# Softmax denominators as extra columns of V, with the division in query rows

### What does this kernel compute?

```python
x = x + self_attn(layernorm(x))        # causal, window of 64 keys
x = x + cross_attn(layernorm(x), ctx)  # 77 keys, mask weight -100, biases
x = x + ffn(layernorm(x))              # sigmoid(xr @ W_r) * (relu(xk @ W_k)**2 @ W_v)
# attention, for each head:
#   probs = softmax(scores);  ctx = probs @ v;  out = concat(heads) @ Wo
# xr, xk mix each row with the row before it
```

### What does the change do?

V's padded heads (32 columns each) now hold, for two heads at a time, 16 columns of values and two columns of ones (columns 16 and 17), so that the matmul with V also gives the denominators; the second set of matmuls goes. All four sequences are collected in one `sums` tile of two banks. When a half of the attention is complete, ScalarE copies `sums` to SBUF (`raw`), eight TensorE transposes put it back into `sums` with the queries as rows, VectorE takes the reciprocals of 64 columns and makes two products into `att`, four transposes turn `att` into `proj[1]`, and ScalarE copies it to `attT`. `project_out` and its place on the engines move accordingly; on VectorE the input's moments now come before the residual sum of the tail. The core of the diff:

```diff
+        raw = sb("raw", [P, 2, QB, T])
+        den_inv = sb("den_inv", [P, 2, QB, H // 2])
+        att = sb("att", [P, QB, H, DH])
...
-        sums = [stack.enter_context(nc.psum_tensor(f"sums{n}", [P, 4, T], F32)) for n in range(2)]
+        sums = stack.enter_context(nc.psum_tensor("sums", [P, 2, QB, T], F32))
...
+            def take_sums(dst, done, done_value, turned, q, ready):
+                act.wait_ge(done, done_value)
+                if later(q):
+                    act.wait_ge(turned, q)
+                nc.scalar.activation(dst[:, :, :, :].rearrange("p a b t -> p (a b t)"),
+                                     sums[:, :, :, :].rearrange("p a b t -> p (a b t)"), ACT.Copy).then_inc(ready, 1)
+
+            def take_turned(dst, made, used, q, ready):
+                act.wait_ge(made, q + 1)
+                if later(q):
+                    act.wait_ge(used, q)
+                nc.scalar.activation(dst[:, :, :].rearrange("p b t -> p (b t)"), proj[1][:, :], ACT.Copy)\
+                    .then_inc(ready, 1)
...
# ScalarE's order
                 if body:
-                    for k in range(4):
+                    for k in range(2):
+                        exp_self(k)
+                if tail:
+                    take_turned(cattT, cattT_made, co_made, t, cattT_ready)
+                if body:
+                    for k in range(2, 4):
                         exp_self(k)
...
                     high_part(q_parts, proj[1][:, :], q_made, q_stored, 32, q_hi, n)
+                if body:
+                    take_sums(raw, pv_done, 8 * s + 8, raw_turned, s, raw_ready)
+                if head:
                     mid_part(q_parts, q_rest, q_left, q_mid, n)
                 if back:
                     exp_cross(0)
+                if body:
+                    take_turned(attT, attT_made, o_made, s, attT_ready)
...
                     mid_part(cq_parts, cq_rest, cq_left, cq_mid, s)
+                if back:
+                    take_sums(craw, cpv_done, 8 * u + 8, craw_turned, u, craw_ready)
...
# VectorE
-            def normalize(b, q, pv, inv, inv_ready, att, ready, used):
...
-                nc.vector.reciprocal(inv[:, b % 2, :], sums[b % 2][:, 1, :]).then_inc(inv_ready, 1)
...
-                nc.vector.tensor_tensor(att[:, b, :], sums[b % 2][:, 0, :], inv[:, b % 2, :], ALU.mult)\
-                    .then_inc(ready, 1)
+            def normalize(q, turned, inv, inv_ready, dst, ready, dst_turned):
+
+                dve.wait_ge(turned, q + 1)
...
+                den = sums[:, :, :, :].rearrange("p a b (i c) -> p a (b i) c", i=4)
+                nc.vector.reciprocal(inv[:, :, :, :].rearrange("p a b (i j) -> p a (b i) j", j=2),
+                                     den[:, :, :, 16:18]).then_inc(inv_ready, 1)
+                dve.wait_ge(inv_ready, q + 1)
...
+                for a in range(2):
+                    nc.vector.tensor_tensor(dst[:, :, :, :].rearrange("p b (i j a) d -> p a (b i) j d", j=2, a=2)[:, a],
+                                            den[:, a, :, 0:16].rearrange("p n (j d) -> p n j d", j=2),
+                                            inv[:, a].rearrange("p b (i j) -> p (b i) j", j=2).unsqueeze(3)
+                                            .to_broadcast([P, 4 * QB, 2, DH]), ALU.mult).then_inc(ready, 1)
...
+                if tail:
+                    normalize(t, craw_turned, cden_inv, cden_ready, catt, catt_ready, cattT_made)
+                if head:
+                    dve.wait_ge(x_loaded, 16 * n + 16)
+                    moments_of(0, x_in, n)
                 if tail:
                     dve.wait_ge(co_made, t + 1)
                     dve.wait_ge(x1b_ready, t + 1)
...
                 if body:
-                    normalize_self(3)
-
+                    normalize(s, raw_turned, den_inv, den_ready, att, att_ready, attT_made)
+                if head:
+                    spread(v_heads, proj[0], P, v_made, pv_done, v_ready, n)
...
# TensorE
                 for a in range(2):
                     for g in range(4):
-                        nc.tensor.matmul(dst[32 * g:32 * g + 32, 0, :], values[:, b, 4 * g + 2 * j + a, :],
...
+                        last = nc.tensor.matmul(sums[32 * g:32 * g + 32, a, b, :], values[:, b, 4 * g + 2 * j + a, :],
+                                                probs_in[:, g, a, :], start=(j == 0), stop=(j == 1),
+                                                tile_position=(0, 32 * g))
+                last.then_inc(done, 1)
+
+            def turn_sums(src, ready, q, turned):
+                pe.wait_ge(ready, q + 1)
                 for a in range(2):
-                    for g in range(4):
-
-                        last = nc.tensor.matmul(dst[32 * g:32 * g + 32, 1, :], head_ones[:, 2 * j + a, :],
...
+                    for b in range(QB):
+                        last = nc.tensor.transpose(sums[:, a, b, :], src[:, a, b, :], ident[:, :])
+                last.then_inc(turned, 1)
+
+            def turn_att(src, ready, q, made):
+                pe.wait_ge(ready, 2 * q + 2)
+                for b in range(QB):
+                    last = nc.tensor.transpose(proj[1][:, T * b:T * b + T],
+                                               src[:, b].rearrange("p h d -> p (h d)"), ident[:, :])
+                last.then_inc(made, 1)
...
                 def attend_self(k):
-                    if k >= 4 and k % 2 == 0:
-                        pe.wait_ge(att_ready, 4 * s + k // 2 - 1)
+                    if k == 0 and tail:
+                        pe.wait_ge(catt_ready, 2 * t + 2)
...
                 def attend_cross(k):
-                    if k >= 4 and k % 2 == 0:
-                        pe.wait_ge(catt_ready, 4 * u + k // 2 - 1)
+                    if k == 0 and body:
+                        pe.wait_ge(att_ready, 2 * s + 2)
...
                 if tail:
+                    turn_sums(craw, craw_ready, t, craw_turned)
+                if body:
+                    pe.wait_ge(shift_in, 64 * s + 64)
+                    self_scores(0)
+                    self_scores(1)
+                if tail:
...
-                    project_out(cattT, CO, catt_ready, t, proj[1], co_made)
-                if body:
-                    pe.wait_ge(shift_in, 64 * s + 64)
-                    self_scores(0)
-                    self_scores(1)
+                    turn_att(catt, catt_ready, t, cattT_made)
+                if body:
                     self_scores(2)
+                if tail:
+                    project_out(cattT, CO, cattT_ready, t, proj[1], co_made)
...
                     attend_self(7)
-
-                if body:
...
-                    project_out(attT, SO, att_ready, s, proj[1], o_made)
...
+                if body:
+                    turn_sums(raw, raw_ready, s, raw_turned)
...
                     cross_scores(0)
+                if body:
...
+                    turn_att(att, att_ready, s, attT_made)
+                if back:
                     cross_scores(1)
+                if body:
+                    project_out(attT, SO, attT_ready, s, proj[1], o_made)
```

More of the change, by code:

```diff
@@ L85, in decoder_layer @@
         pick_lo = sb("pick_lo", [P, 2, HALF], BF16)
-        head_ones = sb("head_ones", [P, 4, 32])
         one = sb("one", [P, P])
@@ L125, in decoder_layer @@
         probs = sb("probs", [P, 3, 4, 2, T])
-        den_inv = sb("den_inv", [P, 2, T])
+        raw = sb("raw", [P, 2, QB, T])
+        den_inv = sb("den_inv", [P, 2, QB, H // 2])
+        att = sb("att", [P, QB, H, DH])
         attT = sb("attT", [P, QB, T])
@@ L146, in decoder_layer @@
         cprobs = sb("cprobs", [P, 2, 4, 2, T])
-        cden_inv = sb("cden_inv", [P, 2, T])
+        craw = sb("craw", [P, 2, QB, T])
+        cden_inv = sb("cden_inv", [P, 2, QB, H // 2])
+        catt = sb("catt", [P, QB, H, DH])
         cattT = sb("cattT", [P, QB, T])
@@ L219, in decoder_layer @@
         pv_done = sem("pv_done")
+        raw_ready = sem("raw_ready")
+        raw_turned = sem("raw_turned")
         den_ready = sem("den_ready")
         att_ready = sem("att_ready")
+        attT_made = sem("attT_made")
+        attT_ready = sem("attT_ready")
         o_made = sem("o_made")
@@ L258, in decoder_layer @@
         cpv_done = sem("cpv_done")
+        craw_ready = sem("craw_ready")
+        craw_turned = sem("craw_turned")
         cden_ready = sem("cden_ready")
         catt_ready = sem("catt_ready")
+        cattT_made = sem("cattT_made")
+        cattT_ready = sem("cattT_ready")
         co_made = sem("co_made")
@@ L440, in _ @@
                 nc.gpsimd.memset(zeros, 0.0).then_inc(pad_zeros, 1)
+            pool.wait_ge(pad_zeros, 4)
+            for heads in (v_heads, cv_heads):
+                for j in range(2):
+                    nc.gpsimd.memset(heads[:, :, :, :].rearrange("p b (i j a) c -> p (b i) j a c", j=2, a=2)
+                                     [:, :, j, :, 16 + j:17 + j], 1.0).then_inc(pad_zeros, 1)
```

(83 more changed lines are left out.)

### What does the profiler show before the change?

One profiled execution on the slowest core, in us unless ns is written; L12 is line 12 of the kernel. 1 busy time (PEld: TensorE's weight loads), 2 busy tenths in 40 slices (PEclk: granted clock), 3 DMA queues, 4 the chain that ended last, 5 costly groups with the idle time before them and its releaser, 6 DMA issues.

```text
span 1090.4 us, 33918 instructions
## 1 busy us (share of the span) xinstructions
PE 861.6 (79%) x13841; PEld 607.6 (56%) x13967; DVE 680.5 (62%) x1540; ACT 422.2 (39%) x600; POOL 194.7 (18%) x176
## 2 busy tenths in 40 slices
PE   2376788888888888889888887988888888888564
PEld 1243465656665555656565565656656565656443
DVE  6534567676676667677675667666676667665523
ACT  1031344434444344434343443434444344432322
POOL 4401111212120212112020211211121211111101
PEclk9986899999999999989897999999999999988857
DMA  1515353444444353534334353443444353530300
GB/s 40 102 28 120 79 122 80 101 95 88 94 84 90 79 127 78 129 78 96 71 79 90 78 129 78 97 91 64 93 107 92 77 129 78 129 67 15 80 12 10
DMA packets 81307, 92.03 MB, mean 84 GB/s; under 512 B 14943, under 2 KB 75058, under 8 KB 76654
## 3 DMA queue, kind: packets, MB, share of 16 engines
q1 hardware_dynamic: 81262, 91.39, 38.6%
HBM read 53.08 MB, written 37.17 MB: 83 GB/s over the span
## 4 chain that ended last, share of the span: by engine, by line
PE 35%; DMA 26%; issue 12%; SPq 10%; ACT 7%; DVE 5%; POOL 4%; POOLq 0%; ACTq 0%; DVEq 0%
DMA q_stack<-q_scr 11%; DMA cq_stack<-cq_scr 10%; SPq L332 5%; DMA q_scr<-q_parts 4%; PE score L1047 4%; PE sums L999 4%; PE sums L1006 3%; PE score L975 3%; PE score L971 3%; PE score L986 3%; SPq L324 3%; PE score L1063 2%; PE score L1059 2%; POOL cq_parts L455 2%; PE proj L1102 2%
## 5 line engine op out<-in xcount | busy, mean ns | idle before, releaser
L548 ACT ACTIVATE cprobs<-score 77x1024 f32<-77x1024 f32 x128 | 129.8, 1015 | 216.1 <-PE score L1082 213.8
L539 ACT ACTIVATE probs<-score 128x1024 f32<-128x1024 f32 x128 | 129.5, 1023 | 136.1 <-PE score L1063 136.1
L813 DVE TENSOR_REDUCE cneg_max<-score 128x8 f32<-128x616 f32 x128 | 102.4, 800 | 85.6 <-PE score L1047 83.7
L798 DVE TENSOR_REDUCE neg_max<-score 128x8 f32<-128x1024 f32 x64 | 77.5, 1223 | 85.3 <-PE score L975 83.8
L1047 PE MATMUL score<-ck_stack,cq_stack 99*128 99x77 bf16 x1024 | 61.6, 206 | 49.9 <-DMA cq_stack<-cq_scr 38.4
L1047 PEld LDWEIGHTS score<-ck_stack,cq_stack 99*128 99x128 bf16 x1024 | 47.8, 102 | 83.0 <-issue 39.4
L999 PE MATMUL sums<-cprobs,cv_heads 128*32 128x128 f32 x2048 | 83.1, 280 | 8.7 <-ACT cprobs L548 8.6
L971 PE MATMUL score<-band,pick_hi 128*128 128x512 bf16 x111 | 43.1, 464 | 58.2 <-DMA q_stack<-q_scr 55.4
L447 POOL TENSOR_TENSOR rstd<-var_eps,neg_half 128x4 f32<-128x4 f32 x48 | 48.6, 1013 | 209.3 <-DVE var_eps L743 202.8
L999 PE MATMUL sums<-probs,v_heads 128*32 128x128 f32 x2048 | 85.6, 287 | 0.0
L1082 PE MATMUL score<-cq_stack,ck_stack 128*77 128x256 bf16 x512 | 78.3, 282 | 8.2 <-DMA cq_stack<-cmax_mid 8.2
(11 more groups left out here) (143 smaller groups left out, 1450.3 us busy)
## 6 DMA issues: line engine op xcount, KB each, us to landing
k_stack<-k_scr SPq DMA_DIRECT2D x32, 384.0 KB, 5.7
ck_stack<-ck_scr SPq DMA_DIRECT2D x32, 231.0 KB, 4.0
k_scr<-k_parts SPq DMA_DIRECT2D x32, 192.0 KB, 2.8
q_scr<-q_parts SPq DMA_DIRECT2D x32, 192.0 KB, 2.9
q_stack<-q_scr SPq DMA_DIRECT2D x32, 192.0 KB
cq_scr<-cq_parts SPq DMA_DIRECT2D x32, 192.0 KB, 2.8
cq_stack<-cq_scr SPq DMA_DIRECT2D x32, 192.0 KB
x_in<-in_x_dram SPq DMA_DIRECT2D x16, 256.0 KB, 3.0
```

The source lines that it names most:

```text
L539: nc.scalar.activation(probs[:, k % 3].rearrange("p g a q -> p (g a q)"), score[ST_SLOT[k]][:, :], ACT.Exp).then_inc(exp_done, 1)
L548: nc.scalar.activation(cprobs[0:TC, k % 2].rearrange("p g a q -> p (g a q)"), score[k % 2][0:TC, :], ACT.Exp).then_inc(cexp_done, 1)
L798: nc.vector.tensor_reduce(neg_max[:, 1, :, bb + kind], score[k % 2][:, :].rearrange("p (g k) -> p g k", g=G), AX_X, ALU.max, negate=True). ...
L813: nc.vector.tensor_reduce(cneg_max[:, a, :, b].rearrange("p (n i) -> p n i", n=2), src, AX_X, ALU.max, negate=True).then_inc(cmax_taken, 1)
```

### What were the times without the change?

| | before |
|---|---|
| time, median of 3 runs | 1109.87 us |
| the profiled execution's time | 1092.22 us |
| its span | 1090.4 us |
| TensorE busy (matmul) | 861.6 us, 79% |
| VectorE busy | 680.5 us, 62% |
| ScalarE busy | 422.2 us, 39% |
| GpSimd busy | 194.7 us, 18% |
| mean granted TensorE clock | 0.931 |
| chain that ended last: PE / DMA / issue / SP queue / ACT / DVE | 35% / 26% / 12% / 10% / 7% / 5% |

### What was predicted before the run?

Bound: a loop of latencies closing once per quad, about 61 us. Per quad 0.3 + 0.8 - 0.44, or 0.7 us, makes 11 us over 16 quads, plus 2 us in the drain: 1123 us, range 1096 to 1152.

### What happened to the run time?

Run time went up by 3.8%.

The changed kernel is slower: 1146.33 us median of 10 runs against 1107.26 us of the kernel before beside it, ratio 1.0385, 95% interval 1.0334 to 1.0436. Its profiled execution took 1139.28 us, with a span of 1137.5 us. Matmul busy time fell from 861.6 to 806.9 us and VectorE's from 680.5 to 570.1 us, net of the added turns (transposes on TensorE), copies and products, so the removed work is really gone; the time went into waits.

What follows compares the result with a forecast made beforehand.

Steps and rivals of the forecast that it cites:

- The loop: Whole kernel: latencies close a loop once per quad, about 61 us; most removed work lies in the two trips' shadow.
- What the removal wins: First cross score to next query projection: four attends each 0.44 us shorter, of which one counts, 0.44 us a quad.
- The copy in front of the query's middle part: Self half, ScalarE: the added copy sits before the query's middle part and delays the trip by about 0.3 us.
- The step that failed: Cross half: tail's normalization starts some 5 us later; the input's rows' turn holds the first cross score 0.8 us late.
- The 1.7 us back: VectorE, cross half: moving the input's moments ahead gives 1.7 us back; input's normalized rows end near 491.3 instead of 487.9.
- the serial chain of copy, turns, division and turns back: Cross half: added serial work starts the tail's normalization some 5 us later; first cross score 0.8 us late.
- The drain: End of the kernel, beyond the 16 quads: 2 us longer.
- The clock: TensorE idles more in both trips, granted clock falls in more stretches, 2 us lost in ten more quads: 1143 us.

### Why was the prediction right or wrong?

It foretold 1123 us, 1.2% above the 1109.87 us that it started from; the changed kernel is 3.9% slower than the kernel before, at 1146 us. The direction held, and so did the reason why removed work would be worth little. One term was far too small.

The main cause is the order of VectorE's work on two layer norms, which the change altered beside the softmax. Each step normalizes the next quad's input rows and the tail's rows, the input of the feed-forward. The changed kernel takes the input's moments before the tail's residual sum, and normalizes the input's rows before the tail's. So the sum stands behind the input's load, and the tail's rows come last, though TensorE turns them first and has everything else, the first cross score among it, in line behind. From the cross queries' projection to the first cross score it took 25.3 us instead of 19.4 us (means of 13 steps). With nothing but the two normalizations swapped back the changed kernel took 1103.8 us, level with the kernel before (ratio 1.001, 0.9975 to 1.0045); with the moments put back too, 1089.6 us (0.988, 0.981 to 0.996). The new order alone, put into the kernel before, cost 7.0% (1179.1 us).

- **The loop.** That latencies close a loop once per quad, and that work inside the trips through DRAM is worth little, was right. The stretch with the query's trip hardly moved (17.5 to 17.7 us). The kernel before without its ones matmuls was not faster at all, but 1.0% slower.
- **What the removal wins.** Between the first cross score and the next query projection 0.44 us was counted, one of four attends; at full clock this stretch went from 14.4 to 13.8 us, so 0.6 us. Its mean over the loop fell by 1.2 us, as quads in which it took 15.7 to 16.0 us, six of 13 in the trace before (two of them at a granted clock of 0.89), were gone.
- **The copy in front of the query's middle part.** Put at 0.3 us; the stretch with the query's trip, in which it stands, grew by 0.2 us.
- **The step that failed.** The prediction let the tail's work on VectorE start 5 us later, took off 1.7 us, as "moving the input's moments ahead gives 1.7 back", and so had the input's rows end 3.4 us later, with their turn (transpose on TensorE) holding the first cross score 0.8 us late. Counted from the cross queries' projection, the input's rows did end 3.5 us later (16.1 to 19.6 us), but they were no longer the last. The prediction kept the order of the two normalizations, while the change swaps them: the tail's rows ended 6.7 us later (13.9 to 20.6 us), and TensorE had their turn, scores, an attend and the input's turn to do, 4.7 us, before the first cross score. That score came 6.0 us late instead of 0.8 us. GpSimd, which still makes the tail's rstd first, added to it: VectorE's first normalization, now the input's, waits for both rstd, 1.0 us each, and the tail's rows wait for 2.04 us of input rows besides.
- **The 1.7 us back.** The move gave nothing back, and that the 3.4 us came out is luck. It put the input's load (2.4 us of VectorE's idle time) in front of the residual sum, which started at 12.9 us and with VectorE's order as before at 11.6 us, and it took the input's moments out of the time in which GpSimd makes the tail's rstd. With VectorE's order as before the input's rows ended 0.5 us sooner, and the stretch grew by 1.2 us (19.4 to 20.6 us), near the 0.8 us put down for the serial chain of copy, turns, division and turns back.
- **The drain.** Put at 2 us longer; the part after the last query projection was 5.9 us shorter.
- **The clock.** That idle time would lower the granted clock in more stretches was named as the danger. It happened, but elsewhere than in the self scores, which ran at full clock in all 13 periods (8.0 us each). It hit what follows the new wait: behind 6.94 us of standstill the clock was 0.50, and an attend took 1.08 instead of 0.64 us. From the tail's turn to the input's TensorE took 3.8 us, against 2.5 us at full clock in the kernel before, which had ones matmuls in it as well. That the 1143 us given for this danger lie near the measured time is luck: they had nothing of VectorE's order, which made the loss.

What one swap costs cannot be read from a statement's length: the normalization of the input's rows takes 2.04 us, but swapping it back brought the tail's rows 3.0 us sooner and took 3.5 us off the stretch (25.3 to 21.8 us).

### What carries over to other kernels?

Read the order of every engine's statements in a diff, the small moves too: here the reordered layer norms outweighed a rewritten softmax by about four to one in the medians (5.1%, from 1.0385 over 0.9883, against 1.2%). Where one engine serves two consumers, the piece whose consumer stands first in the other engine's line goes first, and work that waits for a load belongs behind, in the time another engine needs anyway. Where a third engine prepares both pieces, as GpSimd does here with the rstd, look at its order too; what a swap of GpSimd's order alone would give was not tried. Where a loop of trips bounds the kernel, as here, busy time removed inside a trip can return as waiting, and as a slower clock as well.

### What did the runs show of the hardware?

Taking 4096 matmuls out of a kernel made it slower by 1.0%, and TensorE's clock fell with it: the same self scores took 8.04 us at a granted clock of 1.00 and 11.65 us at 0.59, after a wait of 3.37 us. A wait's length alone does not tell: in the kernel before, the self scores ran at 0.67 after 2.54 us of waiting in one quad, and at 1.00 after 2.94 us in the quad before it. The Trainium skill, in "TensorE: Matmul & The Clock Gate", Part 1 on the clock gate, gives two levels of this clock, 1.2 GHz and 2.4 GHz. By that page the lower level halves the rate; the trace agrees, with 0.50 in the stretch behind the 6.94 us of standstill and 1.00 in full-speed stretches.
